# Mixture of experts after a recurrence: weights split ahead of time and kept in DRAM, routed tiles of 128 tokens

## What was changed

- While the recurrence runs, ScalarE and GpSimd split all 18 experts' weights (16 routed, 2 shared), 306 columns per step, and SyncE stores both parts to DRAM (`w_split`), 4 steps' columns at a time. The host lays the raw weights out as one array `w_all`, 4352 columns of 128 partitions per expert.
- Expert loads bring the two parts, 2 x 2.23 MB, straight into one of two slots of `ring`; the splitting next to the tiles is gone. A run is the row of tiles of one expert: each expert is loaded once per run, the load of run r waits until the last tile of run r - 2 is done. TensorE reads from `tile_at` and `tile_loads` at which column a tile's weights begin and which load it needs.
- Routed tiles have 128 slots (NT = 79). The tokens are stationary and the weights moving for gate and up, 352 columns each, so that the hidden values come out with tokens on the partitions and are transposed before down. TensorE does gate of tile t+1, the transposes, up of tile t+1, and down of tile t.
- The routing computes the runs (some 20 small VectorE operations more), and its tables lie in the stage buffer.

```diff
-EXPERT_LOADS = 3
+EXPERT_LOADS = 2
+WCOLS = KC * 2 * I + NCH * D
 TILES = N // P
 TILE = 256
 SUB = TILE // P
-NT = (N * TOPK + E * (TILE - 1)) // TILE
+RTILE = P
+NT = (N * TOPK + E * (RTILE - 1)) // RTILE
+RING = 2
+CHUNK = EALL * WCOLS // T
+GROUP = 4 * CHUNK
+NGROUP = T // 4
...
+        s_eraw, s_ehi, s_elo, s_ehst, s_elst = (sem("g_e" + n) for n in ("raw", "hi", "lo", "hst", "lst"))
+        w_room = [b[:].rearrange("p k n -> p (k n)").bitcast(F32) for b in (wi_hi, wi_lo)]
+        e_raw, e_hi = ([room[:, q * GROUP:(q + 1) * GROUP] for q in range(2)] for room in w_room)
...
+            sp.wait_ge(s_in_out, G * NBLK)
+            def load_raw(g, q):
+                sp.dma_start(e_raw[q], w_all[:, bass.ds(g * GROUP, GROUP)]).then_inc(s_eraw, 16)
+            def store_group(g, q, raws):
+                cols = bass.ds(g * GROUP, GROUP)
+                wait(sp, s_ehst, 16 * g)
+                sp.wait_ge(s_ehi, 4 * g + 4)
+                sp.dma_start(w_split[0][:, cols], e_hi[q]).then_inc(s_ehst, 16)
+                sp.wait_ge(s_eraw, 16 * raws)
+                sp.wait_ge(s_elo, 4 * g + 4)
+                sp.dma_start(w_split[1][:, cols], e_raw[q]).then_inc(s_elst, 16)
+            for q in range(2):
+                wait(sp, s_eraw, 16 * q)
+                load_raw(q, q)
+            def next_group(g, q):
+                store_group(g, q, g + 2)
+                sp.wait_ge(s_elst, 16 * g + 16)
+                load_raw(g + 2, q)
+            for q in range(2):
+                next_group(q, q)
+            with sp.Fori(1, NGROUP // 2 - 1) as i:
+                for q in range(2):
+                    next_group(2 * i + q, q)
+            for q in range(2):
+                store_group(NGROUP - 2 + q, q, NGROUP)
+            for st in (s_ehst, s_elst):
+                sp.wait_ge(st, 16 * NGROUP)
...
+            def expert_rest(t, l):
+                q, cols = l // 4, slice(l % 4 * CHUNK, (l % 4 + 1) * CHUNK)
+                pool.wait_ge(s_ehi, t + 1)
+                pool.tensor_tensor(e_raw[q][:, cols].bitcast(F32R), e_raw[q][:, cols], e_hi[q][:, cols], ALU.subtract)\
+                    .then_inc(s_elo, 1)
+            def steps(t0, last):
+                for l in range(TURN):
+                    for a in range(2):
+                        save(t0 + l, a)
+                    if not (last and l == TURN - 1):
+                        for a in range(2):
+                            input_term(t0 + (l + 1), a, False)
+                    expert_rest(t0 + l, l)
             for a in range(2):
                 input_term(0, a, True)
-            with pool.Fori(0, T - 1) as t:
-                for a in range(2):
-                    save(t, a)
-                for a in range(2):
-                    input_term(t + 1, a, False)
-            for a in range(2):
-                save(T - 1, a)
+            with pool.Fori(0, T // TURN - 1) as i:
+                steps(i * TURN, False)
+            steps(T - TURN, True)
...
+            def expert_first(t, l):
+                q, cols = l // 4, slice(l % 4 * CHUNK, (l % 4 + 1) * CHUNK)
+                if l % 4 == 0:
+                    act.wait_ge(s_eraw, 4 * t + 16)
+                    wait(act, s_ehst, 4 * t - 16)
+                nc.scalar.copy(e_hi[q][:, cols].bitcast(F32R), e_raw[q][:, cols]).then_inc(s_ehi, 1)
                     candidate(1, t)
+                    expert_first(t, l)
...
-def load_expert(sp, w_gate_up, w_down, e, gu, d, loaded):
-    sp.dma_start(gu[:], w_gate_up[bass.ds(e, 1)].rearrange("o (k p) n -> p (o k) n", p=P)).then_inc(loaded, 16)
-    sp.dma_start(d[:, 0:2, :], w_down[bass.ds(e, 1), 0:2 * P, :].rearrange("o (k p) n -> p (o k) n", p=P)).then_inc(loaded, 16)
-    sp.dma_start(d[0:I - 2 * P, 2, :], w_down[bass.ds(e, 1), 2 * P:I, :].rearrange("o p n -> p (o n)")).then_inc(loaded, 16)
+def load_expert(sp, w_split, e, ring, at, loaded):
+    for part in range(2):
+        sp.dma_start(ring[:, (2 * at + part) * WCOLS:(2 * at + part + 1) * WCOLS].bitcast(F32), w_split[part][:, bass.ds(e * WCOLS, WCOLS)])\
+          .then_inc(loaded, 16)
...
+                nc.vector.tensor_scalar(s.tile_at[:], turns[:], float(2 * WCOLS), None, ALU.mult).then_inc(s_eid, 1)
...
+            for r in range(E):
+                wait(sp, s_ld, 16 * EXPERT_LOADS * r)
+                e = sp.value_load(s.run_expert[0:1, r:r + 1], min_val=0, max_val=E - 1)
+                if r >= RING:
+                    sp.wait_ge(s_y, sp.value_load(s.run_begin[0:1, r - RING + 1:r - RING + 2], min_val=1, max_val=NT + 1))
+                load_expert(sp, w_split, e, s.ring, r % RING, s_ld)
+            sp.wait_ge(s_add, 16 * NT)
...
+                pool.indirect_dma_start(x_in[t % 2], None, x_rows, bass.IndirectOffsetOnAxis(ap=s.slots[:, t, 0:1], axis=0))\
+                    .then_inc(s_x[t % 2], 16)
             def add(t):
-                pool.wait_ge(s_yout, SUB * (t + 1))
-                wait(pool, s_add, 16 * SUB * t)
-                for j in range(SUB):
-                    token = s.slots[:, SUB * t + j, 0:1]
-                    pool.indirect_dma_start(sums, bass.IndirectOffsetOnAxis(ap=token, axis=0), y_sb[t % 2][:, j, :], None,
-                                            compute_op=ALU.add).then_inc(s_add, 16)
-            gather(0)
-            gather(1)
-            gather(2)
+                pool.wait_ge(s_yout, t + 1)
+                wait(pool, s_add, 16 * t)
+                pool.indirect_dma_start(sums, bass.IndirectOffsetOnAxis(ap=s.slots[:, t, 0:1], axis=0), y_sb[t % 2], None,
+                                        compute_op=ALU.add).then_inc(s_add, 16)
+            for t in range(4):
+                gather(t)
             for t in range(NT):
+                if t > 0 and t + 3 < NT:
+                    gather(t + 3)
                 add(t)
-                if t + 3 < NT:
-                    gather(t + 3)
...
+        def _(act_e):
+            def x_first(t, q):
+                act_e.wait_ge(s_xT, t + 1)
+                wait(act_e, s_u, t - 1)
+                nc.scalar.copy(x_hi[q], ps_t[:]).then_inc(s_xhi, 1)
+            def silu(t, q):
+                act_e.wait_ge(s_g, t + 1)
+                wait(act_e, s_hT, t - 1)
+                nc.scalar.activation(act[q][:, 0:I], ps_g[q][:, 0:I], ACT.Silu).then_inc(s_silu, 1)
+            def hid_first(t, q):
+                act_e.wait_ge(s_hT, t + 1)
+                wait(act_e, s_y, t)
+                nc.scalar.copy(hid_hi[q], ps_h[:, 0:NCH * P]).then_inc(s_hhi, 1)
+            def step(t, q):
+                if within(t + 1):
+                    silu(t + 1, 1 - q)
+                hid_first(t, q)
+                if within(t + 2):
+                    x_first(t + 2, q)
+            x_first(0, 0)
+            silu(0, 0)
+            x_first(1, 1)
+            run_tiles(act_e, step)
...
+            def x_rest(t, q):
+                dve.wait_ge(s_xhi, t + 1)
+                nc.vector.tensor_tensor(x_lo[q], ps_t[:], x_hi[q].bitcast(F32), ALU.subtract).then_inc(s_xlo, 1)
+            def product(t, q):
+                dve.wait_ge(s_u, t + 1)
+                dve.wait_ge(s_silu, t + 1)
+                nc.vector.tensor_tensor(act[q][:, 0:I], act[q][:, 0:I], ps_u[q][:, 0:I], ALU.mult).then_inc(s_h, 1)
+            def hid_rest(t, q):
+                dve.wait_ge(s_hhi, t + 1)
+                nc.vector.tensor_tensor(hid_lo[q], ps_h[:, 0:NCH * P], hid_hi[q].bitcast(F32), ALU.subtract).then_inc(s_hlo, 1)
             def weighted(t, q):
-                wait(dve, s_add, 16 * SUB * (t - 1))
-                for j in range(SUB):
-                    dve.wait_ge(s_y, SUB * t + (j + 1))
-                    slot_weight = s.slots[:, bass.ds(SUB * t + j, 1), 1].bitcast(F32)
-                    nc.vector.tensor_scalar(y_sb[q][:, j, :], s.ps_y[j][:], slot_weight, None, ALU.mult).then_inc(s_yout, 1)
-            def step(h, q, first, last):
-                t = 2 * h + q
-                def ahead(lo, hi):
-                    if not last:
-                        weights_lo(*after(h, q), lo, hi)
-                if not first:
-                    weighted(t - 1, 1 - q)
-                ahead(0, 2)
-                product(t, 0)
-                ahead(2, 3)
-                hid_lo(t, 0)
-                ahead(3, 4)
-                product(t, 1)
-                ahead(4, 5)
-                hid_lo(t, 1)
-                ahead(5, 7)
-                product(t, 2)
-                hid_lo(t, 2)
-                if not last:
-                    x_lo(t + 1)
-            weights_lo(0, 0, 0, PIECES)
-            x_lo(0)
+                wait(dve, s_add, 16 * (t - 1))
+                dve.wait_ge(s_y, t + 2)
+                nc.vector.tensor_scalar(y_sb[q], ps_y[q][:], s.slots[:, bass.ds(t, 1), 1].bitcast(F32), None, ALU.mult)\
+                  .then_inc(s_yout, 1)
+            def step(t, q):
+                hid_rest(t, q)
+                if within(t + 2):
+                    x_rest(t + 2, q)
```

(207 more changed lines are left out.)

148 lines of the change are left out of this document (31 added, 117 removed).

## What the kernel has to compute

```python
h = gru_scan(cond, x)                  # 256 steps, batch 8, width 512
x = x + attention(h)                   # 32 query heads, 8 key heads, causal
t = channel_attention(x, cond)         # 16 heads
# experts: H = 512, I = 352, E = 16, top 4, scale 16, 2 shared experts
logits = t @ gate_w.T                  # 2048 tokens x 16
grouped = where(group in top 2 of 4 groups, logits, 0)
topk_w, topk_ids = top_k(softmax(grouped), 4)
combine[token, topk_ids] += 16 * topk_w
for e in range(16):
    out += combine[:, e, None] * ((silu(t @ wg[e]) * (t @ wu[e])) @ wd[e])
out += (silu(t @ sg) * (t @ su)) @ sd
x = x + out
```

## The kernel as it stood

| | |
|---|---|
| time, median of 3 | 3027.29 us (3025.4 to 3029.14) |
| the profiled execution: its time / span | 3029.49 us / 3027.7 us |
| busy: PE, PEld, DVE, ACT, POOL | 92%, 71%, 62%, 45%, 27% |
| DMA rate in the routed stretch (32nd to 39th of 40 slices) | 221 to 243 GB/s, DMA engines 80% busy and more |
| load of an expert's gate and up / down weights, issue to landing | 1408 KB, 6.2 us / 512 KB and the rest, 7.1 us |
| ScalarE, 128x512 fp32 (L1354) | 597 ns |

### Profiler output for the unedited kernel

One profiled execution on the slowest core, in us unless ns is written; L12 is line 12 of the kernel. 1 busy time (PEld: TensorE's weight loads), 2 busy tenths in 40 slices (PEclk: granted clock), 3 DMA queues, 4 the chain that ended last, 5 costly groups with the idle time before them and its releaser, 6 DMA issues. The chain is left out here.

```text
span 3027.7 us, 103327 instructions
## 1 busy us (share of the span) xinstructions
PE 2787.8 (92%) x39374; PEld 2154.2 (71%) x39374; DVE 1875.0 (62%) x7148; ACT 1354.1 (45%) x3628; POOL 805.6 (27%) x1787
## 2 busy tenths in 40 slices
PE   7999999999999799899659999998799799999996
PEld 3499999999999676667313333325799799999996
DVE  4377777777777454445457667771642677777774
ACT  3234444344444244445226666664222455555553
POOL 0022222222222332232322121200053344444442
PEclk9955555555555799999869999996899899999998
DMA  3100000000000122222053443423010798998985
GB/s 139 42 1 0 0 0 0 0 0 0 0 0 0 53 76 63 63 65 55 31 108 68 84 84 67 80 37 115 21 51 21 221 240 239 233 243 228 243 236 147
DMA packets 130204, 254.27 MB, mean 84 GB/s; under 512 B 21360, under 2 KB 51824, under 8 KB 126944
## 3 DMA queue, kind: packets, MB, share of 16 engines
q1 hardware_dynamic: 105920, 197.02, 22.5%
q0 software_dynamic: 23104, 49.36, 9.2%
q10 hardware_dynamic: 1056, 6.29, 0.5%
HBM read 197.08 MB, written 58.94 MB: 85 GB/s over the span
## 5 line engine op out<-in xcount | busy, mean ns | idle before, releaser
L1584 PE MATMUL e_gu<-x_hi,gu_hi 128*128 128x256 f32 x1512 | 429.9, 284 | 14.3 <-DVE d_lo L1817 7.2
L1584 PE MATMUL e_gu<-x_hi,gu_lo 128*128 128x256 f32 x1512 | 429.1, 284 | 0.0
L1584 PE MATMUL e_gu<-x_lo,gu_hi 128*128 128x256 f32 x1512 | 427.6, 283 | 0.0
L1410 DVE TENSOR_REDUCE neg_max<-c_s 128x1 f32<-128x512 f32 x512 | 317.8, 683 | 126.8 <-PE c_s L1478 126.0
L1354 ACT ACTIVATE w_stage<-c_t 128x512 f32<-128x512 f32 x512 | 281.3, 597 | 159.9 <-PE c_t L1487 158.9
L434 PE MATMUL ps_r<-h,w_lo 128*128 128x8 f16 x4096 | 332.4, 169 | 0.0
L438 PE MATMUL ps_n<-h,w_hi 128*128 128x16 f16 x4096 | 331.5, 174 | 0.0
L434 PE MATMUL ps_n<-h,w_lo 128*128 128x8 f16 x4096 | 326.7, 168 | 0.0
L438 PE MATMUL ps_z<-h,w_hi 128*128 128x16 f16 x4096 | 317.9, 174 | 0.0
L438 PE MATMUL ps_r<-h,w_hi 128*128 128x16 f16 x4096 | 314.3, 174 | 0.0
L434 PE MATMUL ps_z<-h,w_lo 128*128 128x8 f16 x4096 | 313.1, 168 | 0.0
(11 more groups left out here) (284 smaller groups left out, 7130.7 us busy)
## 6 DMA issues: line engine op xcount, KB each, us to landing
w_stage<-w_gate_up SPq DMA_DIRECT2D x26, 1408.0 KB, 6.3
raw_gu<-w_gate_up SPq DMA_DIRECT2D x23, 1408.0 KB, 6.2
q_st<-q_parts SPq DMA_DIRECT2D x128, 128.0 KB, 2.9
w_stage<-w_down SPq DMA_DIRECT2D x26, 512.0 KB, 7.2
raw_d<-w_down SPq DMA_DIRECT2D x23, 512.0 KB, 7.1
q_parts<-parts SPq DMA_DIRECT2D x32, 192.0 KB, 2.5
q_st<-q_parts SPq DMA_DIRECT2D x32, 192.0 KB, 3.1
q_parts<-parts SPq DMA_DIRECT2D x16, 384.0 KB, 2.6
```

What stands on the lines that cost most here:

```text
L1410: nc.vector.tensor_reduce(neg_max[l % 2][:, i:i + 1], ps_s[RING[i]][:], AX_X, ALU.max, negate=True)\
L1584: mm = pe.matmul(into[0:rows, half * TILE:(half + 1) * TILE], a[:, k, off:off + rows], b[:, k, :], start=(k == 0 and n == 0), stop=(k == K ...
```

## Forecast, written ahead of the run

In the routed stretch the chain of adds, 7.0 us per tile, was to bound the kernel, slightly above TensorE's 6.7 us. Sum: 3027 - 84 + 25 + 7 - 4 + 10 = 2981 us, 8 times in 10 between 2930 and 3045 us.

## On the chip

The edit cost 1.8% of the run time.

The changed kernel takes 3080.58 us, median of 4 runs (3077.2 to 3089.95), against 3027.09 us before (median of 4 runs); the ratio is 1.0181, 95% interval 1.0158 to 1.0205. It is slower, by 1.8%. The profiled execution spans 3075.4 us, 47.7 us more than the 3027.7 us of before.

| from, to | before | after | difference |
|---|---|---|---|
| start to the first gather of the routed stretch | 2353.7 us | 2358.9 us | +5.2 |
| from there to the issue of the last add to `sums` | 653.9 us | 606.7 us | -47.2 |
| from there to the end | 20.1 us | 109.8 us | +89.7 |

The account below looks back on a forecast made before the run.

Parts of the forecast that it names:

- the one on the expert loads: Routed stretch: a 4.46 MB expert load takes 19 us; charged 25 us for short runs, 7 us for the later first load.
- A tile on TensorE: Routed stretch: a tile of 128 tokens takes TensorE 3.85 + 2.07 + 0.76 = 6.7 us, against 13.54 us for 256 before.
- Reading registers on TensorE: Routed tiles: TensorE reading a register per tile from on-chip memory could slow the kernel, on a smaller scale than slow adds.
- The adds as the limit: Routed stretch: each indirect add waits for the one before, 1.82 + 5.2 = 7.0 us; 79 tiles make 553 us, 84 less.
- case for a slower kernel: Routed stretch: landings of 7 us beside loads, adds every 8.8 us, 79 tiles 695 us, end about 3098 us; slower overall 0.18.
- Loads and short runs: Routed stretch: two slots hide a 19 us load only behind runs of three tiles or more; 25 us charged for short runs.
- The splitting in the recurrence: Recurrence: copy and subtraction fit into idle ScalarE and GpSimd time; 10 us charged for first group's load and last group's stores.
- The start of the routed stretch: The first routed load can't start before the shared experts are done: 7 us more than before.
- At the shared experts: The 7.17 us wait for the second split goes, the routing chain grows by about 3 us: 4 us less.

## Afterwards

### Why the prediction was wrong

The forecast was 2981 us, 46 us faster; the kernel took 3080.58 us, 53 us slower than before.

**The main cause is loads that nobody uses.** The step that failed is the one on the expert loads: the prediction charged 7 us for the first and 25 us for short runs, and counted no load after the last tile. It took for granted that all 16 experts get tokens. In this input they don't: 8 experts have tiles, SyncE still loads 16, and a load for a run without tiles waits for the end of tile 79, the last. Seven of them, 4.46 MB each, are issued from 2963 to 3051 us (88.4 us) with nothing left to compute, ahead of the copy to the output. With the load loop cut to the 8 runs that exist and nothing else changed, the kernel took 2980.8 us, 99.8 us less than the changed kernel. That this is the forecast time to the microsecond is luck: 26 us too much for the adds stand against 24 us too little for the loads (six stalls of about 8 us, 49 us, where 25 us were charged), and smaller errors make up the rest.

**A tile on TensorE: right.** The forecast was 6.7 us for 128 tokens by the trace of the kernel before; measured 6.67 us. A product that moves 352 columns of weights past stationary tokens costs what was interpolated: 1.90 to 1.93 us for 12, 160 ns each. Reading registers on TensorE cost nothing that shows.

**The adds as the limit, 7.0 us per tile: wrong.** The forecast said that each add waits until the one before has landed, and added an issue of 1.82 us to a landing of 5.2 us. A landing is counted from the start of its issue. For the pairs of adds of the kernel before, the first's issue plus the second's landing is a fair sum; for a single add it counts the issue twice. Two adds of which the second waited for the first were issued 5.5 us apart (landing 4.8 us, 1.59 us of issue in it), which hides under 6.67 us; 71 of 79 adds waited for their data. The term was 26 us too dear (79 x 0.33 us). The forecast's case for a slower kernel (3098 us: landings of 7 us, a cycle of 8.8 us) has the same double count.

**Loads and short runs, 25 us: wrong in kind.** The forecast feared that runs of few tiles would not cover the 19 us of a load. Runs are long, with 8 for 79 tiles, a load takes 14.6 us, and TensorE waited for weights once, 4.7 us at the first tile. What a load costs is the gather that starts beside it: landing 11.9 us instead of 4.2 us. The forecast named slow landings beside loads only for the adds and for the slower side, as a slowdown of every tile. They came for the gathers, on seven tiles, with about 6 us of idling each and some 8 us with the lower clock after it, 56 us in all. A gather has little to spare: the one issued at 2437.4 us was needed at 2443.3 us (TensorE's 6.1 us of idling ended at 2449.4 us), 5.9 us for a landing of 4.2 us, so a delay of more than 1.7 us reaches TensorE. With 8 loads and the same bytes in rows of 2.2 KB instead of 17.4 KB, in 16 transfers instead of 2, the slowest gather landed after 7.9 us and the kernel took 2954.5 us against 2980.8 us. Beside a load the queue of the loads and that of the gathers and adds moved about one packet for one, 131 to 130 in 6 us with long rows and 215 to 210 in 3 us with short ones, so with long rows the gathers got a small share of the engines' time (24% against 68%). The length of the rows is therefore a cause that is shown, and a gather does not have to wait for all bytes issued ahead of it. The Trainium skill, "DMA: Bandwidth & Descriptors", section "Queues, rings and completion order", states that each DMA engine goes round the queues that have work at packet granularity and drains a whole packet before it switches. With that rule the traces agree: the loads' packets are 16.4 KB in one kernel and 2.1 KB in the other, and the counts are near one for one in both.

What share of the gain the rows have is not taken apart, as the 16 issues also spread the load over 8.85 us instead of 0.81 us. With 17.4 KB rows kept and at most 0.56 MB in flight the gathers beside one load landed after 7.1 us in the median, and the slowest beside any load after 8.1 us; a load then took 46 us, more gathers met it, and the kernel stayed at 2980.8 us. What is left with short rows (6.5 to 7.9 us instead of 4.2 us) is open. Part of it is that beside a load no packet of GpSimd's queue moved for 4.9 us (long rows) and 4.7 us (short rows) after an add had been issued, where it is some 2.1 us without a load; why is not known.

**Ahead of the routed stretch: small, one sign off.** The splitting in the recurrence was charged 10 us; the first attention starts 4.8 us later and ends 0.3 us later, so by its end the delay has gone. The start of the routed stretch, from the first gather to the first gate, was charged 7 us more; it is 14.7 us (2358.9 to 2373.6 us) instead of 12.1 us, 2.6 us more. At the shared experts 4 us were to be gained. The wait of 7.17 us for the second split of their weights did go, but the routing chain that computes the runs (28 VectorE operations from 2195.4 to 2209.6 us) held a product of the gate's chunks, and TensorE waited 7.9 us for it: from the routing's first products to the first gather it is 281.6 us instead of 280.4 us, nothing gained.

### What to carry to other kernels

When a loop bound is the most that can be needed, ask of each piece of work what it does in the turns that are not needed, and what the last wait of the kernel stands behind: a load that no tile reads can end the kernel. The tiles deserve the same question: 68 of the 79 hold tokens in this input, and the other 11 cost 6.67 us each, 73 us by this estimate. When loads become fewer and larger, look at who else uses the DMA engines: the price was paid by a 0.26 MB gather with 1.7 us of slack, and cutting the load into 16 transfers with 2.2 KB rows instead of 17.4 KB ones gave 26 us back. A landing time that is counted from the issue already contains the issue. And a cost taken from operations that come in pairs is not the cost of one that comes alone.

### What the runs showed of the hardware

- A gather of 128 rows of 2 KB lands after 4.2 us alone, 6.5 to 7.9 us beside a load in 2.2 KB rows and 11.7 to 11.9 us beside one in 17.4 KB rows.
- Beside a load the two queues moved 131 and 130 packets in 6 us (loads in 17.4 KB rows, 2.00 MB to 0.26 MB) and 215 and 210 in 3 us (2.2 KB rows, 0.41 MB to 0.52 MB).
- Transfers of 4.46 MB in 17.4 KB rows ran, with nearly nothing beside them, at 312 GB/s on average with one expert awaited before the next was issued (2965 to 3051 us).
- In the 6.1 us of idling ahead of 2449.4 us TensorE's granted clock fell from 1.00 to 0.50, and it was still 0.50 from 2450 to 2453.5 us. With short rows, where the waits behind the start were 2.1 us at most, it stayed at 1.00 from 2390 to 2930 us. With long rows and 0.56 MB in flight it was 0.50 three times for 3.4 us (2625, 2662.6 and 2782.1 us), after 2.0 to 2.2 us of idling.
- ScalarE's copy of 306 columns took 0.43 us and GpSimd's subtraction of as many 0.84 us, 256 times beside the recurrence, and the recurrence was not longer for it (last products at 1005.6 and 1005.8 us).
